# Node stage of a graph network: softmax weights made three pairs ahead in four slots, and the next pair's exponential moved ahead of the logarithm

## The edit

Three edits. `rec` and `wrc` get four slots in place of two, with the index q % 4 on DVE and POOL; DVE makes the weights of three pairs before its loop and of pair q+3 in iteration q (before: two, and q+2), and waits for the slot's reader four pairs back. On ACT, `exponent(q+1)` stands in front of the logarithm of pair q, and so in front of its wait for `v_var`. The number of instructions and of transfers is the same.

```
-        rec, wrc = (gpiece(4 * HG).rearrange("p (s t h) -> p s t h", s=2, t=2) for _ in range(2))
+        rec, wrc = (gpiece(8 * HG).rearrange("p (s t h) -> p s t h", s=4, t=2) for _ in range(2))
...
-                if q >= 2:
-                    dve.wait_ge(u_scaled, q - 1)
+                if q >= 4:
+                    dve.wait_ge(u_scaled, q - 3)
                 ck(v.tensor_tensor(dsum, aq[:, :, 0:HG], aq[:, :, HG:2 * HG], ALU.add))
-                ck(v.reciprocal(rec[:, q % 2], dsum))
-                v.tensor_tensor(wrc[:, q % 2], aq[:, :, HG:2 * HG], rec[:, q % 2], ALU.mult).then_inc(rec_ready, 1)
+                ck(v.reciprocal(rec[:, q % 4], dsum))
+                v.tensor_tensor(wrc[:, q % 4], aq[:, :, HG:2 * HG], rec[:, q % 4], ALU.mult).then_inc(rec_ready, 1)
...
-            weights_of(0)
-            weights_of(1)
+            for q in range(3):
+                weights_of(q)
...
-                if q + 2 < NP:
-                    weights_of(q + 2)
+                if q + 3 < NP:
+                    weights_of(q + 3)
...
+                if q + 1 < NP:
+                    exponent(q + 1)
                 act.wait_ge(v_var, q + 1)
                 a.activation(var2[:, s, 0:2], mvp[:, s, :, 1], ACT.Ln, bias=epsn).then_inc(v_log, 1)
-                if q + 1 < NP:
-                    exponent(q + 1)
```

More of the change, by code:

```diff
@@ L590, in scale_sums @@
                     pool.wait_ge(a_sum, q - 1)
-                g.tensor_tensor(heads(uu[:, s]), heads(acc[:, 2 * q:2 * q + 2, 0:D]), wide(rec[:, s]), ALU.mult)
+                g.tensor_tensor(heads(uu[:, s]), heads(acc[:, 2 * q:2 * q + 2, 0:D]), wide(rec[:, q % 4]), ALU.mult)
                 pool.wait_ge(n_in[q % 4], 32 * (q // 4) + 32)
-                g.tensor_tensor(heads(t1[:, s]), heads(xpl[:, q % 4]), wide(wrc[:, s]), ALU.mult).then_inc(u_scaled, 1)
+                g.tensor_tensor(heads(t1[:, s]), heads(xpl[:, q % 4]), wide(wrc[:, q % 4]), ALU.mult).then_inc(u_scaled, 1)
             for q in range(4):
```

## What the kernel has to compute

```
xn = layernorm(x)
xp = (xn @ W).reshape(n, 4, 64)                  # four heads
ex = exp(leaky_relu(a_src[src] + a_dst[dst]) - amax[dst])
agg = segment_sum(xp[src] * ex / segment_sum(ex, dst), dst)
x = x + elu(agg + bias) + mix(xn)                # mix: the linear-attention layer
z = layernorm(x)
x = x + (z + ffn(top half of z by z @ wr))       # ffn on the selected nodes only
```

## Baseline

| what | value |
|---|---|
| median of 3 runs | 3194.72 us (3194.56 to 3195.56) |
| profiled execution, its own time | 3195.1 us |
| its span in the trace | 3193.3 us |
| first and last start of L553 (one per pair) | 2489.1 and 2734.2 us |
| DVE busy, 2500 to 2720 us | 163.81 of 220 us |
| POOL busy, 2500 to 2720 us | 170.69 of 220 us |
| ACT busy, 2500 to 2720 us | 127.42 of 220 us |
| mean share of the 16 DMA engines, 2500 to 2720 us | 0.88, 257 GB/s |

### Profiler output for the unedited kernel

One profiled execution on the slowest core, in us unless ns is written; L12 is line 12 of the kernel. 1 busy time (PEld: TensorE's weight loads), 2 busy tenths in 40 slices (PEclk: granted clock), 3 DMA queues, 4 the chain that ended last, 5 costly groups with the idle time before them and its releaser, 6 DMA issues.

```text
span 3193.3 us, 38619 instructions
## 1 busy us (share of the span) xinstructions
PE 2129.0 (67%) x8271; PEld 1513.0 (47%) x8271; DVE 1907.1 (60%) x4819; ACT 731.0 (23%) x2199; POOL 2109.1 (66%) x2189
## 2 busy tenths in 40 slices
PE   4547458866667676566767767676762455269998
PEld 3335235544444444444544545444541111158887
DVE  7995458877777777655555555555553677742222
ACT  2224231211111111022222222222210455222221
POOL 4727667777777777777777777777772777144443
PEclk9679678988888888788888888888886788579999
DMA  5537644444444444555555555555553788211111
GB/s 172 151 110 235 105 113 125 126 123 125 124 126 124 124 125 123 132 145 152 152 152 152 153 152 153 154 152 155 150 130 73 211 259 258 85 30 59 53 56 45
DMA packets 259969, 426.67 MB, mean 134 GB/s; under 512 B 73682, under 2 KB 165748, under 8 KB 259764
## 3 DMA queue, kind: packets, MB, share of 16 engines
q0 software_dynamic: 96592, 260.07, 31.5%
q1 hardware_dynamic: 163300, 165.80, 16.4%
HBM read 337.21 MB, written 88.48 MB: 133 GB/s over the span
## 4 chain that ended last, share of the span: by engine, by line
POOL 37%; PE 22%; issue 18%; DVE 15%; DMA 4%; ACT 2%; DVEq 1%; ACTq 1%; POOLq 1%; SPq 0%
POOL G L1234 30%; PE bank L2033 7%; PE bank L916 5%; PE bank L925 5%; DMA G<-tab_d,sidx 3%; POOL G L1211 2%; DVE G L1645 2%; PE bank L1984 2%; POOL rows_d L1218 1%; PE bank L2014 1%; POOL acc L581 1%; POOL G L591 1%; DVE shared L1563 1%; PE bank L611 1%; DVE acc L1661 1%
## 5 line engine op out<-in xcount | busy, mean ns | idle before, releaser
L1234 POOL DMA_INDIRECT G<-tab_d,sidx x1632 | 1549.9, 950 | 517.9 <-issue 481.7
L2033 PE MATMUL bank<-G,ident 128*128 128x264 f32 x3264 | 919.0, 435 | 606.2 <-DVE G L1645 524.0
L2033 PEld LDWEIGHTS bank<-G,ident 128*128 128x128 f32 x3264 | 655.0, 212 | 867.4 <-issue 520.0
L1645 DVE TENSOR_TENSOR G<-G,bank 128x1024 f32<-128x1024 f32 x408 | 491.5, 1215 | 1.8
L1661 DVE TENSOR_TENSOR acc<-acc,bank 128x264 f32 x816 | 348.2, 427 | 192.6 <-PE bank L2033 158.4
L1900 ACT ACTIVATE bank<-work 128x196 f32<-128x196 f32 x51 | 17.2, 338 | 1210.9 <-DVE work L1632 1210.9
L2014 PE MATMUL bank<-kvw,shared 128*128 128x512 f32 x392 | 190.1, 631 | 42.2 <-DVE shared L1563 31.1
L1616 DVE CAST work<-penI 128x64 f32 (+1 forms) x51 | 11.2, 220 | 323.4 <-DMA G<-tab_d,sidx 320.3
L1984 PE MATMUL bank<-G,acc 128*128 128x264 f32 x392 | 133.5, 498 | 97.3 <-DVE acc L1374 75.8
L611 PE MATMUL bank<-G,ident 128*128 128x512 f32 x98 | 78.1, 890 | 157.1 <-POOL G L593 157.1
L889 POOL DMA_INDIRECT out<-G,acc x49 | 48.9, 999 | 193.0 <-DVEq L1004 183.4
(11 more groups left out here) (398 smaller groups left out, 3111.9 us busy)
## 6 DMA issues: line engine op xcount, KB each, us to landing
G<-tab_d,sidx POOLq DMA_INDIRECT x1632
acc<-x_in SPq DMA_DIRECT2D x98, 256.0 KB, 4.1
shared<-xnT_d SPq DMA_DIRECT2D x98, 256.0 KB, 4.0
accP_d<-acc SPq DMA_DIRECT2D x100, 132.0 KB
tab_d<-acc SPq DMA_DIRECT2D x49, 260.0 KB, 3.4
xnT_d<-acc SPq DMA_DIRECT2D x49, 256.0 KB, 2.2
mix_d<-acc SPq DMA_DIRECT2D x49, 256.0 KB, 3.0
G<-mix_d SPq DMA_DIRECT2D x49, 256.0 KB, 4.3
```

The costliest lines, as they stand in the source:

```text
L1234: g.indirect_dma_start(out=G[:, s, t, 0:TR], out_offset=None, in_=tab_d, in_offset=bass.IndirectOffsetOnAxis(ap=sidx[:, s, t:t + 1], axis= ...
L1645: v.tensor_tensor(gm[:, q4], gm[:, q4], W1[:, q4][:, :, :, None].to_broadcast([P, 4, HG, CG]), ALU.mult).then_inc(g_ready, 1)
L2033: last = te.matmul(bank[1 + i % NSB][:, 0:ROW], ident[:, :], G[:, s, i * IT + k, :], start=(k == 0), stop=(k == IT - 1))
```

## On the chip

The kernel now needs 0.95% less time.

The changed kernel takes **3165.16 us** (median of 4 runs, 3163.83 to 3166.19) against 3194.93 us of the kernel before on the same chip (4 runs): ratio 0.9905, 95% interval 0.9891 to 0.9919, 29.8 us less. The forecast was 3167.6 us, in a range from 3165.5 to 3177: the direction and the two-pair loop held, the median lies 0.3 us under the low end of the range. The profiled execution took 3166.19 us with a span of 3164.4 us, where the prediction had 3168.0.

What follows compares the result with a forecast made beforehand. A loop over two pairs was taken to bound the node stage at 5.13 us a pair; 45 x 4.57 = 205.7 plus 8.2 for the last two gave 27.1 us less, 3167.6 us, range 3165.5 to 3177.

Steps and rivals of the forecast that it cites:

- the two-pair loop: Node stage: scaling, sum, exponential, L553 and weights close over two pairs in 10.25 us, 5.13 a pair.
- three waits of the earlier trace rows: Node stage, 43 pairs: ACT's exponential waits for PE's sum, POOL's scaling for DVE's weights, L568 for ACT's inverse deviation.
- Exponential first: ACT: exponential ahead of the logarithm fits into 0.82 us of idle time; the edit by itself is worth nothing.
- the logarithm waits: Rival on ACT: the next pair's sum stays late, the logarithm's 0.26 us joins the loop; 6 us more, 3201; chance 0.03.
- POOL sets 4.54: Iterations 1 to 45: POOL's two scalings and two issued gathers set the pace at 4.54 us a pair.
- lone late iterations: Iterations 1 to 45: 0.03 us a pair added for lone late handoffs between three nearly equal loops, an estimate.
- the 205.7 of the sum: Node stage, iterations 1 to 45: 45 x 4.57 = 205.7 us.
- Transfers: Node stage: costed at nothing; as a rival they bind at 4.75 us a pair, 3175.8 us; chance 0.13.
- ports: Rival: DVE's trio and POOL's scalings block each other, up to 1.05 us a pair, 18.4 us more, 3213; chance 0.04.
- the third trio: DVE ahead of the loop: the extra weights wait for a third gather but have until 2489.1; costed at nothing.
- the floor: Node stage at DVE's 4.53 us alone: 45 x 4.53 + 8.0 = 211.9, 29.0 us less, 3165.7.
- Outside the node stage nothing moves: Stages before and behind the node stage: no change in time, so only the node stage's 27.1 us count.

Runs made afterwards that it cites:

- weights_only: Changed kernel with the old order on ACT, logarithm ahead of the next pair's exponential; weights still three pairs ahead: 3164.43 us, ratio 0.9908 to the kernel before.
- order_only: Kernel before with only the new order on ACT; weights still two pairs ahead in two slots: 3200.06 us, ratio 1.0019 to the kernel before.
- no_wait_end: Changed kernel, but L569 itself signals ACT and DVE doesn't wait for it before the next L553: 3158.76 us, ratio 0.9890 to the kernel before.
- narrow_score: Changed kernel with DVE's score (L538) over 32 of 256 columns: 3155.64 us, ratio 0.9891 to the kernel before.
- narrow_both: Changed kernel with DVE's score over 32 of 256 columns and POOL's scalings over 32 of 64 per head: 3137.47 us, ratio 0.9837 to the kernel before.
- after_again: Changed kernel run once more without an edit: 3165.36 us, ratio 0.9911 to the kernel before.

## Looking back

### Why the prediction was right, and where it was not

**What bounded the kernel: right.** The loop of two pairs, through POOL's scaling, PE's sum, the exponential, L553 and the weights, set 5.13 us a pair. The earlier weights alone remove it (weights_only), and with them all three waits of the earlier trace rows are gone.

**Exponential first, worth nothing: right.** Alone it costs 6.1 us (order_only), beside the earlier weights it is worth nothing in the loop, and 0.7 us at its two ends (weights_only). The prediction's price for the rival "the logarithm waits", 6 us, is what the medians of order_only measured; its profile has 7.7 us from pair 1 to pair 48, so the price was somewhat low and the close agreement in part luck. In the changed kernel that rival didn't occur, since the sum is there in time.

**Who sets the pace: the wrong engine.** "In iterations 1 to 45 POOL sets 4.54; I add 0.03". DVE's 4.53 sets the pace, and POOL's own is 4.48. The 4.54 was read in "the pair that waits for nothing", but POOL did wait there, for a time too short to be listed. DVE's weights for that pair:

```profile
2604.03 0.17 DVE L532 TENSOR_TENSOR G<-acc,G 128x8 f32<-128x8 f32 x1
```

They end at 2604.20, and POOL's L591 starts at 2604.28. The same 0.08 us lie between L532 and L591 in every pair of that kernel from pair 4 on, long wait or none. So 4.54 was DVE's cycle, seen a second time on the engine that follows it; that the sum came near with it is luck. no_wait_end and narrow_score, both of which change DVE alone, move the pace to 4.47. The lone late iterations exist and cost 0.02 us a pair: 204.75 us for 45 iterations (2492.93 to 2697.68), 4.55 each, against the 205.7 of the sum.

**Transfers, ports: right not to count them, the ports with luck.** Transfers were cost at nothing, and narrow_both runs at 323 GB/s. In the loop of the changed kernel L530 lasts at most 0.20 us, so the trio isn't held by the scalings there. But the distance on which the prediction relied, the trio at T+2.63 behind a scaling that ends at T+2.4, was not there. In pair 1 the scaling ends at 2495.57, just as the trio starts:

```profile
2494.52 1.05 POOL L593 TENSOR_TENSOR G<-G 128x512 f32<-128x512 f32 x1
2495.56 0.16 DVE L530 TENSOR_TENSOR G<-acc 128x8 f32<-128x8 f32 x1
```

From there the distance grows by 0.05 us a pair, because DVE is the slower of the two; with POOL the slower, as the prediction had it, the scaling would by the same sum have moved onto the trio. Where DVE was made the faster (no_wait_end, narrow_score) they meet in nearly every pair, at 0.28 to 0.40 us a pair and not the rival's 1.05. Ahead of the loop the two engines did meet: the third trio's L532 lasts 4.35 us, until the last of four scalings ends (2486.62), in time that nobody wants; the prediction cost that trio at nothing, and it is hidden.

**The step that failed: the floor and with it the low end of the range.** "The floor is DVE's 4.53 alone, 45 x 4.53 + 8.0 = 211.9, 29.0 less: 3165.7", and the range began at 3165.5. The stage itself stayed above that floor, with 212.8 us. But the floor held everything else fixed, and three terms beside it, each put at nothing, moved:

- iteration 0 became 0.4 us shorter: 3.75 us from L553 to L553, 4.12 before. Before the change DVE waited there for the inverse deviation, which stood behind the exponential: (row below). With the new order it follows the logarithm directly; with the old one (weights_only) the iteration still takes 4.11 us. So this is the edit of which the prediction said that by itself it "is worth nothing", and the sum started from an unchanged 2493.2, where L553 of pair 1 came at 2492.93;
- behind the last L553 0.4 us fell away (3164.4 - 2705.71 = 458.7 against 459.1), where the prediction had "Outside the node stage nothing moves". The first L720, in the stage behind, comes 14.05 us after the last L553 in both kernels, so this lies further back, in code that wasn't changed. With other kernels the same stretch varies by more (457.8 us in order_only), so it is taken here as spread between executions and not as a gain;
- the runs of one kernel spread over 2.4 us (3163.83 to 3166.19); two profiles of it (after_again) differ by 2.3 us ahead of the node stage and by 0.1 or less in it and behind it. The forecast turned one profiled execution into a median by 0.4 us; the median of the changed kernel lies 1.0 below its profiled execution.

DVE's wait in iteration 0, before the change:

```profile
2492.78 0.16 DVE L568 TENSOR_REDUCE G<-G 128x2 f32<-128x4 f32 x1 [0.42 <-ACT G L633]
```

Against the profiled execution the sum was 1.8 us too long (3168.0 against 3166.2): 0.9 from the pace (4.57 against 4.55), 0.3 from the start of pair 1, 0.2 from the last two pairs (8.03 us, not 8.2), 0.4 behind the stage. That execution lies inside the range; the median does not, by 0.3 us, because no room was left below the floor for iteration 0 and for the spread of the runs. Why the stages ahead differ between executions wasn't tried.

### What to carry to other kernels

A wait that comes in every second iteration is a loop over two iterations: follow it round, add its pieces up, and see which edge can be given more lead; here two more slots and one more iteration of lead made the same pieces harmless. An engine without a listed wait may still be following another: look if its start lies at a fixed distance behind the other's result before taking its cycle for its own. An instruction that waits for something late must not be put in front of one that is ready, unless the late thing has been made early first. When a forecast rests on a floor, the range must still reach below it by the spread of the runs, and by the places at either end of the loop that the floor takes as fixed.

### What the runs showed of the hardware

In this stage a DVE instruction with two SBUF inputs is held up by POOL's tensor instructions, which have two as well: 4.35 us instead of 0.17 beside four scalings in a row, 1.22 instead of 0.16 beside one pair of them, 0.44 and 0.56 pair after pair in no_wait_end and narrow_score, ending each time within 0.05 us of POOL's last one. In the first case the trace has DVE's instruction starting 0.27 us ahead of POOL's, and yet it lasted to the end of all four. In narrow_score the third trio's L530 starts 0.63 us ahead of the first of them (2479.32) and is held too:

```profile
2478.69 4.71 DVE L530 TENSOR_TENSOR G<-acc 128x8 f32<-128x8 f32 x1 [1.85 <-DMA acc<-accP_d,pos_i]
```

There is an exception: in narrow_both the third trio's L532 starts 0.23 us ahead of POOL's first scaling, lasts 0.26 us and isn't held to the scaling's end. POOL's gathers hold nothing up: in the changed kernel L530 and L532 beside them keep 0.16 to 0.20 us (L530 at 2586.87, while POOL issues a gather from 2586.17 to 2587.16). The Trainium skill, page "SBUF — State Buffer", section "Who interferes with whom", says that the order of issue decides who blocks and, of DVE's 2-port modes, that the one that issues first has the shared ports for its whole instruction and the other blocks fully. That one is held to the other's end agrees here, for two SBUF inputs; which one is held the recorded starts do not tell.

Some iterations of DVE take 4.6 to 4.9 us though nothing that the profile names is late. In the changed kernel L553 follows its predecessor by 4.60, 4.88, 4.86 and 4.69 us at 2511.11, 2538.62, 2566.14 and 2593.47, every sixth pair; in after_again and weights_only the same pairs are late. In narrow_both, at 4.06 us a pair, the long ones come at 2503.11, 2527.83, 2552.52 and 2577.16, again six pairs apart and not the same time apart. So this goes with the place in the program and not with the time. One of them in the changed kernel:

```profile
2536.55 0.26 DVE L561 BATCH_NORM_AGGREGATE bank<-G 128x2 f32<-128x6 f32 x2 [0.50 <-DVE G L557]
```

L561 stands 0.50 us behind L557, where otherwise 0.15 or less. What it is stays open.
